# Gated attention with low-rank experts: four raw buffers for Wk, experts' weights split sooner and in halves, z of the first pair transposed in round two, banks of their own for the last products

### Which function is being tuned?

```python
# x, ctx: 16 x 128 x 1024 (2048 rows of 1024), all float32
Q = layernorm(x) @ Wq.T + bq
K = ctx @ Wk.T + bk
x = x + tanh(g_xattn) * softmax(Q @ K.T / 32) @ ctx        # 128 x 128 scores per batch entry
h = layernorm(x)
scores = (h @ router_w.T) @ keys.T                         # 64 experts, the best 16, softmax over them
z = (h @ A_w.T).reshape(..., 64, 8) * gate[..., None]      # rank 8 each, 512 columns
x = x + tanh(g_ffn) * (z.reshape(..., 512) @ B_w.T) * 2
```

### What was edited?

Wk's raw blocks get four buffers instead of two. ctx rows 11 to 14 are loaded in slot 9, and c_column(14) moves from slot 11 to slot 10. The high parts of art are written in slot 11 instead of 12, and GpSimd makes all eight low parts before those of cn. bt P1, P7, P2 and P6 are loaded in slot 12 and split before the first pair's normalization; GpSimd's bt splits are two instructions each. In round p = 1 the first pair's z is transposed into banks 2 and 5 behind the first eight expert matmuls; the second xn of pair 1 is transposed into banks 6 and 7. The last pair's seven products each have their own bank, and the additions of the last two pairs come in another order.

```diff
-        wk_raw = at("wk_raw", 96, [P, 2, H2])
+        wk_raw = at("wk_raw", 96, [P, 4, H2])
...
-                     10: (13,), 11: (14,), 12: (15,)}
+                     10: (13, 14), 12: (15,)}
...
+        def zt_bank(p, i):
+            return (2 if p == 0 else 4, 5)[i]
+
+        def xt_bank(p, i):
+            return 6 if (p, i) == (1, 1) else 2 * i
+
-        def o_banks(m):
+        def o_banks(m, p=0):
+            if p == NPAIR - 1:
+                return {P1: 0, P2: 1, P7: 2, P6: 3, P5: 6, P4: 4, P3: 7}[m]
             return {P1: 7, P7: 5, P2: 6, P6: 7, P5: 5, P4: 6, P3: 7}[m]
...
# loads
-                if n >= 2:
-                    sp.wait_ge(wk_lo, n - 1)
-                    sp.wait_ge(v_acc, n - 1)
+                if n >= 4:
+                    sp.wait_ge(wk_lo, n - 3)
+                    sp.wait_ge(v_acc, n - 3)
...
-                if s in (9, 10):
-                    for t in ((11, 12, 13), (14,))[s - 9]:
+                if s == 9:
+                    for t in range(11, 15):
...
                         load_cn(0, 0)
+                        load_bt(P1)
+                        load_bt(P7)
+                        sp.wait_ge(sl_done, Q4 * 12)
+                        load_bt(P2)
+                        load_bt(P6)
...
-                    for m in (P1, P7, P2, P6):
-                        sp.wait_ge(sl_done, Q4 * 12)
-                        load_bt(m)
...
# GpSimd
                 tt(art[:, 1, k, :, 0:NB // 2], art_raw[:, k, :, 0:NB // 2], f(art[:, 0, k, :, 0:NB // 2]),
                    ALU.subtract).then_inc(ar_lo, 1)
-                if k == 2:
-                    split_cn(0, 1)
-                if k == 5:
-                    split_cn(0, 0)
+            split_cn(0, 1)
+            split_cn(0, 0)
...
-                tt(bt[m][:, 1, :, :], bt_raw[m][:], f(bt[m][:, 0, :, :]), ALU.subtract).then_inc(bt_lo, 1)
+                for k in range(2):
+                    tt(bt[m][:, 1, k, :], bt_raw[m][:, k, :], f(bt[m][:, 0, k, :]), ALU.subtract).then_inc(bt_lo, 1)

             split_bt(P1)
-            split_cn(1, 1)
-            split_cn(1, 0)
             split_bt(P7)
             split_bt(P2)
             split_bt(P6)
+            split_cn(1, 1)
+            split_cn(1, 0)
...
# ScalarE
+                if s == 11:
+                    act.wait_ge(art_in, 32)
+                    act.wait_ge(c_done, 15)
+                    split_art(range(4))
                 if s == 12:
-                    act.wait_ge(art_in, 32)
-                    split_art(range(3))
                     split_cn(0, 1)
...
+                if s == 11:
+                    split_art(range(4, KD))
                 if s == 12:
-                    split_art(range(3, 6))
                     split_cn(0, 0)
...
+            for m in (P1, P7, P2, P6):
+                split_bt(m)
             square(0, 0)
...
-                if p == 0:
-                    split_bt(P7)
-                    split_bt(P2)
-                    split_bt(P6)
...
# VectorE, last two pairs (way_out)
+                dve.wait_ge(o_done, o_count(q, P5))
+                tt(x_of(q, 0, 1), x_of(q, 0, 1), ps[:, o_banks(P5, q), :], ALU.add).then_inc(v12_set, 1)
+                tt(x_of(q, 1, 1), x_of(q, 1, 1), ps[:, o_banks(P5, q), :], ALU.add).then_inc(oy_set, 1)
                 dve.wait_ge(ou2_set, q + 1)
+                dve.wait_ge(v12_set, 2 * q + 1)
+                tt(x_of(q, 0, 1), x_of(q, 0, 1), o_u2[:], ALU.add).then_inc(v12_set, 1)
+                if then:
+                    take_o12(q)
                 dve.wait_ge(oe_set, q + 1)
                 tt(o_e[:], o_u2[:], o_e[:], ALU.add).then_inc(ou3_set, 1)
-                tt(x_of(q, 0, 1), x_of(q, 0, 1), o_u2[:], ALU.add).then_inc(v12_set, 1)
-                dve.wait_ge(o_done, o_count(q, P5))
-                dve.wait_ge(v12_set, 2 * q + 1)
-                tt(x_of(q, 0, 1), x_of(q, 0, 1), ps[:, o_banks(P5), :], ALU.add).then_inc(v12_set, 1)
-                own.done(tt(x_of(q, 1, 1), x_of(q, 1, 1), ps[:, o_banks(P5), :], ALU.add))
...
-            take_o12(q - 1)
...
# TensorE
+                if p == 1:
+                    transpose_z(0, 0)
+                    transpose_z(0, 1)
                 if 1 <= p < NPAIR - 1:
                     scores(p + 1)
...
                 if p + 1 < NPAIR:
-                    pe.wait_ge(zg_set, 2 * p + 2)
+                    if p > 0:
+                        pe.wait_ge(zg_set, 2 * p + 2)
                     transpose_xn(p + 1, 1)
...
-                if p < NPAIR:
+                if 0 < p < NPAIR:
                     if p + 1 < NPAIR:
                         pe.wait_ge(pt_lo, p + 2)
                         transpose_z(p, 0)
                     if p >= 1:
-                        if p == NPAIR - 1:
-                            pe.wait_ge(o22_set, q + 1)
-                        else:
-                            pe.wait_ge(oy_set, q + 1)
+                        pe.wait_ge(oy_set, q + 1)
                     transpose_z(p, 1)
...
             q = NPAIR - 1
+            out_product(q, P1)
+            out_product(q, P2)
+            out_product(q, P7)
+            out_product(q, P6)
+            out_product(q, P5)
+            pe.wait_ge(zr_set, 2 * q + 2)
+            out_product(q, P4)
             pe.wait_ge(o12_set, q)
-            out_product(q, P1)
-            pe.wait_ge(o21_set, q)
-            out_product(q, P2)
-            pe.wait_ge(zr_set, 2 * q + 2)
-            out_product(q, P7)
-            pe.wait_ge(op1_set, q + 1)
-            out_product(q, P6)
-            pe.wait_ge(oe_set, q + 1)
-            out_product(q, P5)
-            pe.wait_ge(o11_set, q + 1)
-            out_product(q, P4)
-            pe.wait_ge(ou2_set, q + 1)
             out_product(q, P3)
```

More of the change, by code:

```diff
@@ L183, in gated_xattn_moe @@
         wq_in = [[sem(f"wq_in{i}{h}") for h in range(2)] for i in range(2)]
-        wk_in = sems("wk_in", 2)
+        wk_in = sems("wk_in", 4)
         sum_done, mean_done, wq_hi, wq_lo = (sem(n) for n in ("sum_done", "mean_done", "wq_hi", "wq_lo"))
@@ L285, in load_wk @@
             def load_wk(n):
-                if n >= 2:
-                    sp.wait_ge(wk_lo, n - 1)
-                    sp.wait_ge(v_acc, n - 1)
+                if n >= 4:
+                    sp.wait_ge(wk_lo, n - 3)
+                    sp.wait_ge(v_acc, n - 3)
                 half, k = divmod(n, KD)
-                sp.dma_start(wk_raw[:, n % 2, :], wk_d[k * P:(k + 1) * P, half * H2:(half + 1) * H2])\
-                    .then_inc(wk_in[n % 2], 16)
+                sp.dma_start(wk_raw[:, n % 4, :], wk_d[k * P:(k + 1) * P, half * H2:(half + 1) * H2])\
+                    .then_inc(wk_in[n % 4], 16)
             for k in range(KD):
@@ L503, in split_wk @@
                 pool.wait_ge(wk_hi, n + 1)
-                tt(wk[:, n % 2, 1, :], wk_raw[:, n % 2, :], f(wk[:, n % 2, 0, :]), ALU.subtract).then_inc(wk_lo, 1)
+                tt(wk[:, n % 2, 1, :], wk_raw[:, n % 4, :], f(wk[:, n % 2, 0, :]), ALU.subtract).then_inc(wk_lo, 1)
             def split_left(order, m, k, raw):
@@ L630, in split_wk @@
             def split_wk(n):
-                act.wait_ge(wk_in[n % 2], 16 * (n // 2 + 1))
+                act.wait_ge(wk_in[n % 4], 16 * (n // 4 + 1))
                 if n >= 2:
                     wait_wk_used(act, n - 2)
-                copy(wk[:, n % 2, 0, :], wk_raw[:, n % 2, :], wk_hi)
+                copy(wk[:, n % 2, 0, :], wk_raw[:, n % 4, :], wk_hi)
             def sum_wq(k):
@@ L773, in split_xnt @@
                     act.wait_ge(xnt_done, 4 * p + 2 * i + h + 1)
-                    copy(xnt[i][:, 0, 4 * h:4 * h + 4, :].rearrange("p k t -> p (k t)"), ps[:, 2 * i + h, :], xnt_hi)
+                    copy(xnt[i][:, 0, 4 * h:4 * h + 4, :].rearrange("p k t -> p (k t)"), ps[:, xt_bank(p, i) + h, :], xnt_hi)
             def exp_top(p, i):
@@ L840, in _ @@
                     split_pt(0)
-                if s == 12:
-                    split_art(range(6, KD))
             def split_bt(m):
@@ L850, in _ @@
             normalize(0, 0)
-            split_bt(P1)
             split_cn(1, 1)
@@ L861, in take_zr @@
                     act.wait_ge(zc_lo, 4 * p)
-                copy(zr[:, i, :, :].rearrange("p k t -> p (k t)"), ps[:, (4, 5)[i], :], zr_set)
+                copy(zr[:, i, :, :].rearrange("p k t -> p (k t)"), ps[:, zt_bank(p, i), :], zr_set)
             for p in range(NPAIR + 1):
@@ L901, in _ @@
                         act.wait_ge(v11_set, q)
-                    copy(o_p1[:], ps[:, o_banks(P1), :], op1_set)
+                    copy(o_p1[:], ps[:, o_banks(P1, q), :], op1_set)
                 if p < NPAIR:
@@ L915, in _ @@
                         act.wait_ge(o22_set, q)
-                    copy(o_e[:], ps[:, o_banks(P7), :], oe_set)
+                    copy(o_e[:], ps[:, o_banks(P7, q), :], oe_set)
                 if p < NPAIR:
@@ L929, in _ @@
                         act.wait_ge(o22_set, q)
```

(67 more changed lines are left out.)

### Where does the old version spend its time?

One profiled execution on the slowest core, in us unless ns is written; L12 is line 12 of the kernel. 1 busy time (PEld: TensorE's weight loads), 2 busy tenths in 40 slices (PEclk: granted clock), 3 DMA queues, 4 the chain that ended last, 5 costly groups with the idle time before them and its releaser, 6 DMA issues.

```text
span 543.3 us, 7797 instructions
## 1 busy us (share of the span) xinstructions
PE 517.0 (95%) x2798; PEld 447.8 (82%) x2798; DVE 372.6 (69%) x763; ACT 275.5 (51%) x510; POOL 256.2 (47%) x202
## 2 busy tenths in 40 slices
PE   9999989999999999998896899999999999999976
PEld 8888867888888888886695798999889899988955
DVE  5786744477998679879549465674767657576295
ACT  6664567667555274344465546354454535545130
POOL 2223245374690000409285734929478392955500
PEclk9999999999999999999899799999999999999988
DMA  7879730114387799942995070551808246120122
GB/s 217 263 242 356 263 119 17 40 39 138 103 301 236 307 319 335 354 161 77 350 357 183 2 232 20 202 187 59 309 21 294 94 167 224 48 88 21 59 77 77
DMA packets 48565, 94.49 MB, mean 174 GB/s; under 512 B 2944, under 2 KB 21504, under 8 KB 48400
## 3 DMA queue, kind: packets, MB, share of 16 engines
q1 hardware_dynamic: 46800, 88.49, 47.0%
q10 hardware_dynamic: 1728, 5.52, 3.0%
HBM read 75.12 MB, written 18.87 MB: 173 GB/s over the span
## 4 chain that ended last, share of the span: by engine, by line
PE 82%; DVE 7%; POOL 4%; ACT 3%; issue 2%; DMA 1%; DVEq 0%; SPq 0%; ACTq 0%
PE ps L1417 25%; PE ps L1493 17%; PE ps L1385 14%; PE ps L1512 12%; PE ps L1454 5%; PE ps L1474 4%; PE ps L1483 3%; POOL art L498 2%; DVE xs L944 1%; PE ps L1501 1%; POOL cn L498 1%; DVE rs L944 1%; DVE xs L1141 1%; POOL wk L498 1%; DMA wq_raw<-in_wq 1%
## 5 line engine op out<-in xcount | busy, mean ns | idle before, releaser
L1417 PE MATMUL ps<-ring,lhs 128*128 128x512 f32 x672 | 153.8, 390 | 0.0
L1417 PEld LDWEIGHTS ps<-ring,lhs 128*128 128x128 f32 x672 | 126.0, 188 | 26.6 <-issue 0.5
L1493 PE MATMUL ps<-art,xnt 128*128 128x288 f32 x768 | 108.6, 298 | 0.6 <-DVE xs L1141 0.5
L1493 PEld LDWEIGHTS ps<-art,xnt 128*128 128x128 f32 x768 | 103.5, 189 | 2.2 <-DVE xs L1141 1.8
L1385 PE MATMUL ps<-wq,wk 128*128 128x512 f32 x384 | 88.4, 390 | 4.0 <-POOL wk L498 3.6
L1385 PEld LDWEIGHTS ps<-wq,wk 128*128 128x128 f32 x384 | 71.7, 188 | 20.4 <-ACT wk L623 3.1
L1512 PE MATMUL ps<-bt,zs 128*128 128x512 f32 x336 | 84.8, 403 | 1.2 <-DVE xs L944 0.7
L1512 PEld LDWEIGHTS ps<-bt,zs 128*128 128x128 f32 x336 | 63.4, 193 | 14.4 <-DVE xs L944 1.1
L498 POOL TENSOR_TENSOR cn<-cn_raw,cn 128x512 fp32r<-128x512 f32 x32 | 42.0, 1334 | 44.0 <-ACT cn L623 44.0
L944 DVE TENSOR_TENSOR ring<-bq,ring 128x512 fp32r<-128x512 f32 x40 | 43.3, 1108 | 17.0 <-ACT ring L623 17.0
L498 POOL TENSOR_TENSOR lhs<-lraw,lhs 128x512 fp32r<-128x512 f32 x24 | 38.8, 1648 | 25.5 <-ACT lhs L623 13.3
(11 more groups left out here) (150 smaller groups left out, 769.8 us busy)
## 6 DMA issues: line engine op xcount, KB each, us to landing
bq<-in_ctx_t SPq DMA_DIRECT2D x8, 1024.0 KB, 8.0
g_scratch<-a SPq DMA_DIRECT2D x8, 1024.0 KB, 5.7
xt<-in_x_t SPq DMA_DIRECT2D x8, 1024.0 KB, 7.1
gb<-g_scratch SPq DMA_DIRECT2D x8, 1024.0 KB, 9.7
xs<-in_x SPq DMA_DIRECT2D x16, 512.0 KB, 4.3
cn_raw<-in_ctx SPq DMA_DIRECT2D x16, 512.0 KB, 8.4
out_x<-xs SPq DMA_DIRECT2D x32, 256.0 KB, 2.1
xbuf<-in_x ACTq DMA_DIRECT2D x10, 512.0 KB, 4.5
```

Of the source, the lines that this page charges most:

```text
L1417: last = nc.tensor.matmul(ps[:, s % 2 * 4 + b, :], lhs[m][:, a, k, b * P:(b + 1) * P], ring[:, k, c, :], start=(k == 0 and q == 0), stop=( ...
L1493: last = nc.tensor.matmul(ps[:, 2 * i + h, 0:ZC], xnt[i][:, a, k, :], art[:, c, k, h, :], start=(n < 2), stop=(n >= 46))
```

### What were the times without the change?

| | before |
|---|---|
| time, median of 3 | 545.8 us |
| profiled execution: its time / its span | 545.35 us / 543.3 us |
| mean granted TensorE clock | 0.98 |
| PE busy / weight loads | 517.0 us (95%) / 447.8 us |
| VectorE / ScalarE / GpSimd busy | 372.6 / 275.5 / 256.2 us |
| waits of PE for VectorE at the transposes of xn | 7.4 us in 2 |
| waits of PE for GpSimd at wk / at cn | 3.6 us in 4 / 3.1 us in 1 |
| chain that ended last | PE 82%, VectorE 7%, GpSimd 4%, ScalarE 3% |

### What happened to the run time?

New time over old: 1.0126, so slower.

The changed kernel takes 552.7 us (median of four runs, 551.8 to 553.4) where the kernel before takes 545.8 us: a ratio of 1.0126, 95% interval 1.0109 to 1.0144, or 6.9 us more. The profiled executions stand 8.1 us apart (553.41 and 545.35 us, spans 551.6 and 543.3 us), so a ledger from the two traces adds up to a little more than the medians differ.

What follows compares the result with a forecast made beforehand. The prediction took the TensorE stream, 95% busy, to bound the kernel, so a change pays only where TensorE stands still. Its terms: 545.8 - 4.7 - 2.4 - 0.7 + 8.6 = 546.6 us, range 539.0 to 550.5.

Steps and rivals of the forecast that it cites:

- 7 us for this stop: At the transposes of the first pair's probabilities: TensorE loses about 7 us because VectorE's inverse roots wait beside GpSimd's art splits.
- six tensor products that would wait: In VectorE's inverse roots beside the art splits: six small operations would wait some 7 us for GpSimd's instructions to end.
- The lower clock behind it: Behind TensorE's stop for the probabilities: 1.6 us lost at the lower clock, as at the first attention.
- The gain at the first attention product: Splitting art a slot earlier removes the 3.11 us wait for GpSimd's cn split and the slow matmuls: about 4.7 us.
- the gain of 2.4 us in rounds one and two: bt P7, P2, P6 leave the stretch before the second attention; z's transposes follow the first expert matmuls: 2.4 us together.
- the argument made for art: At art's new place: while GpSimd splits SBUF data, VectorE's small tensor operations wait for the end of each GpSimd instruction.
- The 0.7 us for the last products and for Wk: Last products keep ten VectorE additions, reordered; Wk waits run through ScalarE and GpSimd, not raw buffers: 0.7 us gain together.

### Why was the prediction right in direction and wrong in size?

The forecast was 546.6 us, in a range of 539.0 to 550.5 us; 552.7 us were measured. It leaned to slower by 0.8 us only, with a chance of 0.44 against 0.42 for faster, so the right direction owes much to luck. Below, the lag of an instruction is how much later it starts in the changed kernel than in the kernel before.

**The main cause, and it was the one forecast.** The move of art (the weights of the experts' input product) puts GpSimd's eight splits (10.4 us without a gap) beside VectorE's inverse roots for the first pair's softmax. Six of the small VectorE operations then end only about when the running split ends: 1.2 us instead of 0.2 us. The roots took 8.7 us instead of 2.5 us, and TensorE stood 7.45 us for the probabilities. That this is the cause is shown, not argued: one added wait, which starts the splits behind the roots, brought the stop from 7.45 to 1.25 us and the kernel from 552.7 to 542.4 us, and the move of art alone in the old kernel cost 6.5 us (552.2 against 545.65 us). The prediction said 7 us for this stop. The sum came out, not quite its parts: the slower roots are 6.1 us of the 7.8 us by which the probabilities come later, and the other 1.6 us are a later start of the roots, behind ScalarE, which stood 3.45 us for the load of art. The prediction had no term for that load; with the added wait 1.25 us of the stop were left, and the chain that ended last still ran through the load. It counted six tensor products that would wait; six operations did, but only two of them are tensor products and three are tensor_scalars.

**The lower clock behind it was sized too small.** The prediction took 1.6 us, which is what the twelve matmuls behind the stop of 3.11 us lost in the kernel before. The longer stop was followed by a granted clock of 0.50 over 244 to 248 us and 0.82 over the next four, and the 84 matmuls behind it took 21.79 instead of 19.32 us: 2.5 us.

**The gain at the first attention product came as forecast.** Its wait of 3.11 us for GpSimd's split of cn (the ctx rows it reads) and its half-clock matmuls (4.55 us, now 2.88 us) are gone: 4.8 us, forecast 4.7 us. Up to this place the changed kernel lags 5.5 us, forecast 3.9 us.

**The step that failed is the gain of 2.4 us in rounds one and two**, the first two rounds of the batch pairs. It was counted from the stretch that the splits of bt (the weights of the output products) leave. The places to which they go were not held against VectorE's chain, though the argument made for art applies to them as well. In the changed kernel those rounds lose 1.4 us (lag 5.5 to 6.8 us). The eighth bt split of the early ones still runs when the inverse roots of the first pair's second normalization begin (the first operation takes 0.74 instead of 0.17 us), TensorE's stop before the transposes grows from 1.40 to 2.04 us, and the 40 transposes and score matmuls behind it run at a lower clock and lose 1.7 us (1.39 and 5.10 us instead of 1.07 and 3.74 us). With GpSimd's art splits held back until the roots are through, bt was done in time, TensorE had its full clock at these matmuls (1.00 over 268 to 276 us), and the same two rounds did gain 2.1 us: the mechanism was there, and the price of missing it was left out. The rest of the difference between these two kernels, 1.2 us, lies in round two: behind a stop of 4.6 us that both have, the half clock held until 314 us in the changed kernel (from 304.37 us), and to about 302 us with the wait added (from some 296 us). With art put back and the rest of the change kept, the bt splits hit these roots in full and TensorE stopped for 5.64 us: the whole kernel then took 549.9 us.

**The 0.7 us for the last products and for Wk did not come.** The second transpose of z (the gated experts' output) in the last round does start 2.6 us sooner against its neighbours (lag 7.8 to 5.2 us), but the last products still wait 3.6 us for VectorE, which has the same nine additions (the prediction counted ten) and the split of their operand to do first; and in the new order of the last additions VectorE stands 0.67 us for the fifth product, which it did not before, so that the end comes 0.7 us later still (lag 7.6 to 8.3 us). TensorE's waits for Wk's low parts stay at 3.5 us, although VectorE's waits for the raw blocks fell from 11.0 to 6.2 us (60 to 100 us of the span): the raw buffers did not set them, as the prediction said.

**What stays open.** Between the third attention product and the last pair the lag grows by 0.9 us. A wait of 0.4 us for one attention's addition is part of it; for the rest the profile's list names no wait. The order of the last additions was read from the trace and not tried by itself, and the load of art was not tried at another place.

### What carries over to other kernels?

Before moving work onto an idle engine, ask what the other engines do in that stretch, not only whether the engine is free: here a stretch of GpSimd that looked empty lay beside a chain of 13 tiny VectorE operations on which TensorE waited. The run of eight GpSimd splits cost nearly every operation beside it one split (8.7 us for the chain instead of 2.5 us). Cutting bt splits in halves did not help (the roots beside them took 6.73 us instead of 6.85 us); starting the splits behind the chain did (552.7 to 542.4 us). After freeing a buffer or moving a split, follow every later place where the same two engines meet: in this kernel the collision moved from one set of roots to the next.

### What did the runs show of the hardware that was not expected?

The halves of the bt splits gave VectorE no more room: beside two whole splits (4.70 us) the roots and shift of the second pair ran from 289.53 to 296.38 us, beside four halves (4.98 us) from 296.04 to 302.77 us, 6.85 against 6.73 us.

Not every VectorE operation waits. In the kernel before, while GpSimd split bt (280.44 to 287.54 us), a tensor_scalar of 128x2 took 2.12 us (0.23 us with GpSimd idle), but one of 128x1 0.15 us, and the additions that read PSUM (128x1024) took 1.28 us, as they did with GpSimd idle.

Of TensorE's stops some were followed by full clock and some not: after 1.40 us (kernel before), 1.46 and 1.25 us (the wait added) the next matmuls took their usual time (3.74 us for 32 score matmuls, 19.32 us for 84), while after 2.04 us in the changed kernel the score matmuls took 5.10 us at a granted clock of 0.59 over 276 to 280 us. There 0.6 us more of standing went with 1.7 us lost to the clock. The length of the stop alone does not decide it: after 2.06 us (the move of art alone) and 2.39 us (the wait added), both before an attention product, the twelve matmuls took 2.99 and 3.01 us at a granted clock of 1.00, where the 3.11 us before the first attention product of the kernel before were followed by 0.50. What decides is not shown here.
